# Hidden units in natural order in a conditioned residual LSTM: whole-chunk loads, W2 read contiguously, tokens turned by TensorE

**Trace summary.** One profiled execution on the slowest core, in us unless ns is written; L12 is line 12 of the kernel. 1 busy time (PEld: TensorE's weight loads), 2 busy tenths in 40 slices (PEclk: granted clock), 3 DMA queues, 4 the chain that ended last, 5 costly groups with the idle time before them and its releaser, 6 DMA issues. The chain is left out here.

```text
span 2567.4 us, 168783 instructions
## 1 busy us (share of the span) xinstructions
PE 2348.8 (91%) x78569; PEld 2063.0 (80%) x78569; DVE 1915.0 (75%) x8168; ACT 536.3 (21%) x2115; POOL 41.7 (2%) x28
## 2 busy tenths in 40 slices
PE   4779999999999999999999999999999999999997
PEld 2358888888888888888888888888888888888886
DVE  1127777778877777877777788777777887777776
ACT  1212222222222222222222222222222222222221
POOL 1400000000000000000000000000000000000000
PEclk9989999999999999999999999999999999999999
DMA  8940000000000000000000000000000000000000
GB/s 257 331 134 5 13 12 13 13 13 8 9 13 13 13 13 13 10 7 13 13 13 13 13 11 6 12 13 13 13 13 13 7 10 13 13 13 13 8 8 7
DMA packets 55832, 72.91 MB, mean 28 GB/s; under 512 B 11396, under 2 KB 44368, under 8 KB 54104
## 3 DMA queue, kind: packets, MB, share of 16 engines
q1 hardware_dynamic: 50056, 51.44, 6.4%
q10 hardware_dynamic: 4304, 6.47, 1.0%
q0 software_dynamic: 768, 4.20, 0.6%
HBM read 53.69 MB, written 8.39 MB: 24 GB/s over the span
## 5 line engine op out<-in xcount | busy, mean ns | idle before, releaser
L550 PE MATMUL ps_rec<-wh_parts,h_sb 128*32 128x256 bf16 x49152 | 1464.5, 274 | 137.0 <-DVE h_sb L769 131.8
L550 PEld LDWEIGHTS ps_rec<-wh_parts,h_sb 128*32 128x32 bf16 x49152 | 1222.6, 97 | 370.7 <-DVE h_sb L769 324.3
L738 DVE STREAM_TRANSPOSE xw<-ps_rec 128x256 f32<-128x256 f32 x1024 | 469.1, 458 | 261.9 <-PE ps_rec L550 228.3
L393 ACT ACTIVATE gates<-w_sb 128x64 f32<-128x64 f32 x1024 | 264.6, 258 | 1393.4 <-DVE w_sb L743 1335.4
L489 PE MATMUL ps_prep<-pool_region,wx_sb 128*32 128x128 f32 x16384 | 497.6, 273 | 1.3 <-DVE pool_region L724 0.9
L489 PEld LDWEIGHTS ps_prep<-pool_region,wx_sb 128*32 128x32 f32 x16384 | 450.5, 110 | 3.5 <-issue 1.7
L743 DVE TENSOR_REDUCE w_sb<-xw 128x64 f32<-128x256 f32 x1024 | 427.1, 417 | 17.6
L396 ACT ACTIVATE w_sb<-gates 128x16 f32<-128x16 f32 x1024 | 222.8, 218 | 515.6 <-DVE gates L755 515.6
L760 DVE SCALAR_TENSOR_TENSOR h_sb<-gates,w_sb 128x16 f32<-128x16 f32 x1024 | 198.3, 194 | 145.0 <-ACT w_sb L396 145.0
L765 DVE TENSOR_TENSOR h_sb<-h_sb 128x16 f32<-128x16 f32 x1024 | 197.1, 192 | 34.9
L769 DVE TENSOR_TENSOR h_sb<-h_sb 128x16 f32<-128x16 f32 x1024 | 190.4, 186 | 17.4
(11 more groups left out here) (96 smaller groups left out, 560.7 us busy)
## 6 DMA issues: line engine op xcount, KB each, us to landing
w_sb<-in_L_cond_W_dram SPq DMA_DIRECT2D x16, 2048.0 KB, 24.2
x_sb<-in_x_dram SPq DMA_DIRECT2D x512, 16.0 KB
out_dram<-w_sb SPq DMA_DIRECT2D x512, 16.0 KB
xw<-in_L_cond_Wh_dram POOLq DMA_DIRECT2D x8, 256.0 KB, 7.7
xw<-in_L_cond_Wh_dram ACTq DMA_DIRECT2D x8, 256.0 KB, 7.6
xw<-in_L_cond_Wx_dram POOLq DMA_DIRECT2D x8, 256.0 KB, 9.7
xw<-in_L_cond_Wx_dram ACTq DMA_DIRECT2D x8, 256.0 KB, 9.5
pool_region<-in_L_cond_W_dram SPq DMA_DIRECT2D x1, 1024.0 KB, 9.9
```

Source lines behind the costliest of these rows:

```text
L393: nc.scalar.activation(gates[nh][:, 0:GATES * HG], inputs[nh], ACT.Tanh, scale=0.5).then_inc(gates_done[nh], 1)
L550: last = nc_mm(ps_rec[nh][GROUP * j:GROUP * j + GROUP, 0:GATES * HU], h_bits[:, c, :, 1], rhs[:, :, u0:u0 + HU], start=(first and w == 0), ...
L738: nc.vector.transpose(xw[par][:, nh, :, :, s:s + LEAD], ps_rec[nh][:, 0:GATES * HU]).then_inc(turn_done[nh], 1)
```

**Old kernel.**

| what | value |
|---|---|
| median of three runs | 2568.53 us (2567.22 to 2568.69) |
| profiled execution: time, span | 2569.33 us, 2567.4 us |
| busy: PE, DVE, ACT, POOL | 2348.8, 1915.0, 536.3, 41.7 us |
| granted TensorE clock, mean | 0.994 |
| DMA rate in the first three 64 us slices | 257, 331, 134 GB/s |
| W2 loads | 16 of 2048 KB, median 24.2 us from issue to landing |
| ps_rec turns on DVE (line 738) | 1024 of 458 ns, 261.9 us idle before them |
| ps_rec matmuls on PE (line 550) | 137.0 us idle before them, 131.8 of it ended by DVE h_sb |

**Computes.**

```python
def L0(x, cond):                                   # conditioned low-rank residual layer
    c = layernorm(cond) * ln_gamma + ln_beta
    w = gelu(c @ W1 + bias1) @ W2 + bias2          # W2: 512 x 16384
    a1, b1, a2, b2 = [t.reshape(B, D, R) for t in split(w, 4, axis=-1)]
    u = einsum('btd,bdr->btr', x, a2)
    mid = gelu(x @ base_down + einsum('btr,blr->btl', u, b2))
    v = einsum('blr,btl->btr', b1, mid)
    return x + mid @ base_up.T + einsum('bkr,btr->btk', a1, v)

def L1(x, h0):                                     # LSTM over the 512 tokens
    xW = x @ Wx + b
    for t in range(512):
        a = xW[:, t] + h @ Wh
        i, f, o = sigmoid(first three quarters of a); g = tanh(last quarter)
        c = f * c + i * g;  h = o * tanh(c)
    return all h

x = x + L0(x, cond);  out = x + L1(x, cond)
```

**Change tried.** Hidden units keep their natural order. A chunk of Wh or Wx is one transfer of 128 rows, Wx goes straight to its place, and ScalarE reorders Wh's columns while it scales them. The products with W2 read its columns contiguously; VectorE turns them from PSUM, in place of a copy by VectorE, a turn by TensorE and an add. Rows of a2 and a1 are no longer reordered. x and y are turned by TensorE (`flip_x`, `flip_y`, four transposes each) and copied out of PSUM by ScalarE, in the same steps 7 and 1 of a block. The first TensorE instruction waits for the identity alone. The first block's gelu moves behind all four chunks of Wh; the rows of a1 are turned amid the last round of W2.

```diff
         def _(act):
-            act.dma_start(ident[:], ident_in).then_inc(consts_loaded, 16)
-            act.dma_start(pick[:], pick_in).then_inc(consts_loaded, 16)
+            raw, st = stages
+            act.dma_start(ident[:], ident_in).then_inc(ident_loaded, 16)
...
             nc.scalar.activation(stat[:, 3:4], stat[:, 2:3], ACT.Sqrt).then_inc(ln_root, 1)
+            act.dma_start(raw, chunk(wh, 0)).then_inc(wh_loaded, 16)
+            act.dma_start(up_raw, base_up.rearrange("(k p) l -> p k l", p=P)).then_inc(up_loaded, 16)
...
             for k in range(KC):
-                if k == KC - 1:
-                    gelu_slot(0)
-                st = stages[k % 2]
...
-                nc.scalar.mul(st[:, 0:SIG], st[:, 0:SIG], 0.5).then_inc(wh_halved, 1)
+                act.wait_ge(wh_loaded, 16 * k + 16)
+                if k:
+                    act.wait_ge(wh_split, k)
+                for g in range(GATES):
+                    cols = slice(g * D, g * D + D)
+                    nc.scalar.mul(by_group(st[:, cols]), by_unit(raw[:, cols]),
+                                  1.0 if g == GATES - 1 else 0.5).then_inc(wh_scaled, 1)
+                act.wait_ge(wh_scaled, GATES * (k + 1))
+                if k + 1 < KC:
+                    act.dma_start(raw, chunk(wh, k + 1)).then_inc(wh_loaded, 16)
+                    act.dma_start(wx_sb[:, k + 1], chunk(wx, k + 1)).then_inc(wx_loaded, 16)
                 nc.scalar.copy(wh_parts[:, 0, k], st).then_inc(wh_part1, 1)
                 act.wait_ge(wh_rest1, k + 1)
                 nc.scalar.copy(wh_parts[:, 1, k], st).then_inc(wh_part2, 1)
...
             act.wait_ge(up_turned, KC)
+            act.dma_start(wx_sb[:, 0], chunk(wx, 0)).then_inc(wx_loaded, 16)
+            gelu_slot(0)
+            act.wait_ge(wx_loaded, 16 * KC)
+            for k in range(KC):
+                cell_input = wx_sb[:, k, (GATES - 1) * D:]
+                nc.scalar.mul(cell_input, cell_input, 2.0).then_inc(wx_doubled, 1)
...
+            def turn_x(n):
+                act.wait_ge(x_flipped, n + 1)
+                act.wait_ge(prep_taken, (n - 1) * BT + TAKEN["x1"])
+                nc.scalar.copy(x_t.rearrange("p c t -> p (c t)"), ps_flip[:]).then_inc(x_turned, 1)
+
+            def turn_y(n):
+                act.wait_ge(y_flipped, n + 1)
+                if n:
+                    act.wait_ge(y_stored, 16 * NDMA * n)
+                nc.scalar.copy(y_sb, ps_flip[:]).then_inc(y_turned, 1)
...
         def _(pe):
-            pe.wait_ge(consts_loaded, 16 * 4)
-            pe.wait_ge(small_loaded, 16 * (3 + GATES))
+            pe.wait_ge(ident_loaded, 16)
+            pe.wait_ge(small_loaded, 16 * 4)
...
-                        last = nc_mm(ps_ada[dc % 2][GROUP * g:GROUP * g + GROUP, 0:RG * P], hid_t[:, k],
-                                     tile[:, k, RG * g:RG * g + RG], start=(k == 0), stop=(k == KC - 1),
-                                     tile_position=(0, GROUP * g))
+                        last = nc_mm(ps_ada[dc % 2][GROUP * g:GROUP * g + GROUP, 0:GROUP * R], hid_t[:, k],
+                                     w2_sb[dc][:, k, GROUP * R * g:GROUP * R * (g + 1)],
+                                     start=(k == 0), stop=(k == KC - 1), tile_position=(0, GROUP * g))
...
+            def flip_x(n, bank):
+                pe.wait_ge(*((x_loaded, 16 * NDMA * n) if n else (x0_loaded, 16 * NDMA)))
+                if n > 1:
+                    pe.wait_ge(y_turned, n - 2)
+                for c in range(KC):
+                    last = turn(bank[:, c * P:c * P + P], x_sb[:, c * P:c * P + P], ident[:])
+                last.then_inc(x_flipped, 1)
+
+            def flip_y(n):
+                pe.wait_ge(y_added, n * BT + BT)
+                pe.wait_ge(x_turned, min(n + 3, NB))
+                for c in range(KC):
+                    last = turn(ps_flip[:, c * P:c * P + P], y_t[n % 2][:, c], ident[:])
+                last.then_inc(y_flipped, 1)
...
                     prep(t - s + BT, s, 1 - par)
                 elif s < BT - 1:
                     keep_warm()
+                if s == Y_STEP and t >= BT:
+                    flip_y(t // BT - 1)
+                if s == TURN_SLOT and t // BT + 2 < NB:
+                    flip_x(t // BT + 2, ps_flip)
...
-            for r in range(2, 4):
-                ada_matrix(r)
-            turn_rows(0, ps_prep[1], 4)
+            ada_matrix(2)
+            ada_products(3, 0)
+            turn_rows(0, ps_prep[1], 3)
+            for dc in range(1, KC):
+                ada_products(3, dc)
...
         def _(dve):
+            def ada_turn(r, dc):
+
                 dve.wait_ge(ada_mm[dc], r + 1)
...
+                nc.vector.transpose(ada_raw[dc % 2][:], ps_ada[dc % 2][:, 0:GROUP * R].rearrange(
+                    "p (d r) -> p r d", r=R)).then_inc(ada_turned[dc], 1)
...
-            def turn_x(m16):
-                dve.wait_ge(x_loaded, NDMA * (m16 + 16))
-                nc.vector.transpose(x_t, blocks_of_32(x_sb[:])).then_inc(x_turned, 16)
```

More of the change, by code:

```diff
@@ L40 @@
 NG = P // GROUP
-LOW, HIGH = range(NG // 2), range(NG // 2, NG)
 WARM = 4
@@ L109, in cond_residual_lstm @@
         w2_sb = [sb(f"w2_sb{i}", [P, KC, D * R // KC]) for i in range(KC)]
-        ada_row = [sb(f"ada_row{i}", [P, RG * P]) for i in range(2)]
+        ada_raw = [sb(f"ada_raw{i}", [P, R * GROUP]) for i in range(2)]
         bias2_sb = sb("bias2_sb", [P, 4, KC, R])
@@ L168, in cond_residual_lstm @@
         ps_mid = ps_y
+        ps_flip = ps_ada[1]
         rank_x1_banks = ps_ada[0], ps_turn
@@ L174, in cond_residual_lstm @@
         w1_loaded, up_loaded, down_loaded = sem("w1_loaded"), sem("up_loaded"), sem("down_loaded")
[L175 to L178, removed]
+        wh_loaded, wx_loaded = sem("wh_loaded"), sem("wx_loaded")
         w2_loaded = [sem(f"w2_loaded{i}") for i in range(KC)]
-        x_loaded, y_stored = sem("x_loaded"), sem("y_stored")
+        x0_loaded, x_loaded, y_stored = sem("x0_loaded"), sem("x_loaded"), sem("y_stored")
         padded = sem("padded")
@@ L189, in cond_residual_lstm @@
         ada_mm = [sem(f"ada_mm{i}") for i in range(KC)]
-        ada_rows = [sem(f"ada_rows{i}") for i in range(KC)]
         ada_turned = [sem(f"ada_turned{i}") for i in range(KC)]
@@ L193, in cond_residual_lstm @@
         rows_turned, rows_ready = sem("rows_turned"), sem("rows_ready")
[L194 to L197, removed]
+        wh_scaled, wh_part1, wh_rest1, wh_part2, wh_split = (
+            sem("wh_scaled"), sem("wh_part1"), sem("wh_rest1"), sem("wh_part2"), sem("wh_split"))
+        wx_doubled, bias_doubled = sem("wx_doubled"), sem("bias_doubled")
         prep_mm, prep_taken = sem("prep_mm"), sem("prep_taken")
-        x_turned = sem("x_turned")
-        y_turned = sem("y_turned")
+        x_flipped, x_turned = sem("x_flipped"), sem("x_turned")
+        y_flipped, y_turned = sem("y_flipped"), sem("y_turned")
         rec_mm = [sem(f"rec_mm{i}") for i in pair]
@@ L233, in by_chunk, with of_batch, chunk @@
             return ap.rearrange("p (c b) -> p c b", b=B)
[L235 to L243, removed]
+        def of_batch(tile, b):
+            return tile[bass.ds(b, BT, step=B)]
+        def chunk(w, k):
+            return w[P * k:P * k + P]
         block = ctx.enter_context(nc.Block())
@@ L255, in _ @@
                 row += KC
[L256 to L268, removed]
+            sp.dma_start(vec_rows[row:], bias_g.rearrange("(c p) -> c p", p=P)).then_inc(small_loaded, 16)
             def load_x(n):
-                for src, dst in parts(x, x_sb, n):
-                    sp.dma_start(dst, src).then_inc(x_loaded, 16)
+                for b in range(B):
+                    sp.dma_start(of_batch(x_sb, b), x[b, n * BT:n * BT + BT]).then_inc(x_loaded, 16)
             def store_y(n):
-                sp.wait_ge(y_turned, n * 16 + 16)
-                for dst, src in parts(out, y_sb, n):
-                    sp.dma_start(dst, src).then_inc(y_stored, 16)
+                sp.wait_ge(y_turned, n + 1)
+                for b in range(B):
+                    sp.dma_start(out[b, n * BT:n * BT + BT], of_batch(y_sb, b)).then_inc(y_stored, 16)
             w2_view = w2.rearrange("(k p) o -> p k o", p=P)
@@ L308, in _ @@
         def _(pool):
-            for k in range(2):
-                load_chunk(pool, stages[k], wh, k, wh_loaded_high[k], HIGH)
+            raw, st = stages
+            for b in range(B):
+                pool.dma_start(of_batch(x_sb, b), x[b, 0:BT]).then_inc(x0_loaded, 16)
             for k in range(KC):
-                st = stages[k % 2]
                 pool.wait_ge(wh_part1, k + 1)
@@ L317, in _ @@
                 nc.gpsimd.tensor_tensor(wh_parts[:, 2, k], st, wh_parts[:, 1, k], ALU.subtract).then_inc(wh_split, 1)
[L318 to L325, removed]
         @block.scalar
         def _(act):
-            SIG = (GATES - 1) * D
-            act.dma_start(ident[:], ident_in).then_inc(consts_loaded, 16)
```

(147 more changed lines are left out.)

32 lines of the change are left out of this document (14 added, 18 removed).

**Forecast.** The prediction took setup to be set by W2's stream and the loop by a closed chain between TensorE and the vector engines. 2568.5 - 31 (setup) + 5 (loop) gave about 2543 us, range 2526 to 2560.

**Effect.** Run time went down by 1.1%.

The changed kernel took 2539.82 us in the median (2537.48 to 2543.53, four runs) beside 2567.88 us for the kernel before: a ratio of 0.9894 with a 95% interval of 0.9877 to 0.9911, or 28.1 us. The profiled execution took 2537.48 us, its span is 2535.7 us. The first recurrent matmul divides the span in two: setup fell from 179.77 us to 142.58 us, 37.2 us less; the loop behind it grew from 2387.6 us to 2393.1 us, 5.5 us more.

What follows compares the result with a forecast made beforehand.

Steps and rivals of the forecast that it cites:

- The loop was to lose 5 us: In the loop, TensorE's idle time swallows most of the flips; 0.1 to 0.35 us per block shows, 5 us, 10 at most.
- The wait for the identity alone: At setup's start, TensorE no longer waits for bias2 until 32.94 us; hidden row 10 to 18 us earlier, stream hole closed.
- The next stop: In setup, the gelu, before at 105.83 us, follows four Wh chunks of 15 us: 60 us from about 35, near 97.
- The last four pieces of W2: Late in setup, 8 MB at 331 GB/s need 25 us after a1's products begin near 101: landed at 127 to 130.
- Contiguous reads and turns moved forward: Between W2's last piece and the loop, 24.2 us before, they save about 3 us; the loop starts near 149.
- The fear on the other side: Both flips whole on the loop's chain, 38 us, and a delayed gelu leaving setup only 10: 2597 us; slower had chance 0.08.

**Why the sum was right, and which of its steps were not.**

The main cause: setup lasts as long as its stream of 46 MB and some 22 us of work behind the stream's last piece, and the change lets that stream run at about 410 GB/s from 10 us on, with one short dip near 97 us. Before, it stopped for 10 us and then moved 318 GB/s in the mean from 50 to 155 us. What did it is above all the shape of the loads of Wh, Wx and base_down, 128 rows in one transfer in place of four transfers of 32. With that shape alone undone, the early start and all else kept, the changed kernel took 2568.93 us; the change had brought it to 2539.82 us from 2567.88.

- *The loop was to lose 5 us.* It lost 5.5 (2387.6 to 2393.1 us). The split was as argued, too: the flip of y vanishes in the idle time of its step, the flip of x costs 0.22 us per block. VectorE's turns had been hidden, and their removal gave nothing: a step without a flip takes 4.64 us in both kernels.
- *The wait for the identity alone was to bring the hidden row 10 to 18 us earlier and close a hole in the stream.* It came 23.4 us earlier (TensorE's first instruction at 9.59 us, before at 32.94). But its worth is the hole, not those 23.4 us: in the kernel before, the early start alone gave 10.3 us (2556.7 beside 2566.97), and letting the first products with W2 start another 6.4 us earlier gave nothing more (2557.93). In the changed kernel, a start held back by 20.4 us cost 8.8 us (2548.62).
- *The next stop was to be the gelu behind Wh's split, near 97 us.* This step had the wrong wait. The 15 us for a chunk were right (15.3 measured; four of them from 35 us on make 95, not 97), but the split began at 20.8 us and not at 35, because its first chunk is loaded early. Its last cast ended by 79.4 us, and the gelu ran at 87.95 us after waiting 8.54 us for TensorE, which had itself waited for W2 (8.12 us ahead of the product at 69.60 us, 1.48 us ahead of the one at 74.72). So the stream set the gelu, and the move of the gelu behind the split was harmless. That 97 lay near the measured time was luck: with the loads of 32 rows put back, the gelu came at 122.73 us, again after a wait for TensorE. The prediction had no gain in the stream's rate among its terms, and this gain is the largest one.
- *The last four pieces of W2 were to take 25 us at 331 GB/s behind the first products of a1, from 101 to between 127 and 130 us.* The length came out, 27 us (93.89 to 120.84), but for another reason. 331 was the mean of a 64 us slice in which transfers of 32 rows were in flight; without them the stream moved about 410 GB/s, at which the 8.4 MB need 20.5 us (an estimate). What that saved was lost ahead of it: the stream began on these pieces only behind its dip, in which it waited for TensorE to free W2's buffers. The last piece was in use 6 to 9 us ahead of the forecast because the products of a1 began 7 us ahead of it.
- *Contiguous reads and turns moved forward were to save 3 us behind the last piece.* From its product to the loop it took 24.18 us before and 21.74 after: 2.4 us.

So setup was forecast 31 us shorter and became 37.2 us shorter, the loop 5 longer and became 5.5: 2543 against 2539.82 us. The sum held, inside its range, and this is in part luck: the forecast of the gelu took for granted that W2 would have come that far by 97 us, which it had only through the gain in rate that the prediction did not count. The fear on the other side, both flips whole on the chain and a late gelu, came to nothing.

How the 37.2 us divide is settled within bounds only: 10 to 13 us are the hole (9.9 us of setup by the late start in the changed kernel, 12.9 and 10.7 by the early one in the kernel before), 2.4 us lie behind the last piece, and the 22 to 25 that are left are put to the stream's rate. An estimate from the rates agrees: the 33 MB that 318 GB/s moved from 50 to 155 us would take 81 us at 410, 24 us less. But what is left holds all that was not tried by itself, such as contiguous reads of W2 and VectorE's turns ahead of the last piece. Cutting the loads again cost 35.2 us of setup, more than that; some 4 us of it are a longer stop behind the gelu (an estimate), and it put all four transfers of a chunk on one queue, where the kernel before used two, and this difference was not tried by itself. Whole chunks in the old row order could not be tried at full rate either: as one gathered transfer they ran at 103 GB/s, and the kernel took 2631.65 us.

Why 32 rows are slow is argued, not shown. The traces show that the engines stay busy at nine tenths while they move some 240 GB/s with these transfers in flight and 410 without, and that W2's pieces suffer with them: those issued from 30 to 60 us took 54.1 us to land in the median with the loads cut, 26.6 us with whole chunks. With the loads cut, the slowest slices, at 180 to 230, lie about there. No run shows 32-row transfers by themselves: W2's pieces, which go to all partitions, were in flight beside them.

**What to carry to other kernels.**

When a setup streams weights, read the DMA rate beside the engines' busy share: here engines at nine tenths with 240 in place of 410 GB/s meant badly shaped transfers, and those slowed the well-shaped ones beside them as well. Load whole chunks to all 128 partitions in an order that needs no gather, even if a compute engine must then reorder columns, when that engine has idle time. An earlier start of a chain behind a stream was worth only the time in which the stream would have run dry, about 10 us here.

**What was not expected of the hardware.**

- A load of 64 KB in small packets (bias2) landed 30.6 us after its issue in the kernel before, and held TensorE until 32.94 us. With GpSimd's early loads of Wh left out, TensorE's first instruction, which waits for it, came at 9.12 us. The late start was thus itself a cost of those loads.
- One transfer gathered as 4 blocks of 32 rows moved 103 GB/s with a quarter of the engines busy, where the plain 128 rows moved 410.
- Contiguous reads of W2 halved the time of its products only at the higher clock. The busy time of each engine in single products of the changed kernel (window, its length, PE, PEld, DVE, ACT and POOL busy, granted clock, DMA share, GB/s):

```profile
35.16:38.80 3.64, 3.64 (x32) 1.38 (x32) 0.00 (x0) 0.18 (x1) 0.82 (x1) 0.50 1.02 417
...
59.54:61.47 1.93, 1.93 (x32) 0.94 (x32) 0.00 (x0) 0.00 (x0) 1.93 (x1) 1.00 0.99 403
```

and of the kernel before, with its reads at a stride of 8 columns:

```profile
52.39:56.26 3.87, 3.87 (x34) 1.12 (x33) 0.23 (x2) 2.68 (x2) 1.07 (x1) 1.00 1.00 213
...
145.28:149.17 3.89, 3.89 (x33) 1.28 (x33) 0.00 (x0) 2.02 (x4) 0.00 (x0) 0.53 1.02 421
```

The contiguous product takes 1.93 us at 2.4 GHz and 3.64 us at 1.2 GHz; the strided one takes 3.87 and 3.89 us, whichever the clock. TensorE waited for W2 ahead of all but the first and a1's four products, so little of this can have reached the time; no run reads W2 at a stride in the changed kernel.
